# The softplus sum as two f32 identity products, evicted by ScalarE

**Profiler page.** How to read it: one execution, slowest core, us unless ns; L and a number is a source line. 1 busy time by engine, 2 the same in 40 slices (tenths; PEclk the granted TensorE clock), 3 DMA queues, 4 the chain that set the end, 5 groups by cost and what they waited for, 6 DMA issues and landing times.

```text
span 5473.0 us, 51815 instructions; the slowest of 8 cores (5416.8 to 5473.0 us)
## 1 busy us (share of the span) xinstructions
PE 3247.7 (59%) x10435; PEld 1197.2 (22%) x10640; DVE 4861.8 (89%) x2946; ACT 2810.0 (51%) x4280; POOL 3325.5 (61%) x1596
## 2 busy tenths in 40 slices
PE   3853564733564756557456475766766856733489
PEld 2311221300221312222122131222222312200133
DVE  3169999999999999999999999999999999999623
ACT  3545767745766644444576775445444444434211
POOL 3036767677767666666676766666666666677400
PEclk9975685955685978788668597777766778755678
DMA  7644657622444444444334344344443444421335
GB/s 89 137 129 90 106 139 93 146 56 60 83 119 73 125 110 104 119 106 108 91 79 123 75 126 108 106 119 113 106 111 104 114 110 104 111 53 48 89 129 166
DMA packets 299621, 571.55 MB, mean 104 GB/s; under 512 B 59504, under 2 KB 116720, under 8 KB 298672
## 3 DMA queue, kind: packets, MB, share of 16 engines
q1 hardware_dynamic: 298032, 551.43, 40.6%
q0 software_dynamic: 1280, 16.78, 2.8%
HBM read 502.31 MB, written 99.37 MB: 110 GB/s over the span
## 4 chain that ended last, share of the span: by engine, by line
DVE 46%; issue 22%; PE 13%; ACT 11%; DMA 4%; SPq 1%; POOL 1%; DVEq 1%; ACTq 0%; POOLq 0%
DVE hb L1770 36%; DVE wb L1752 6%; ACT pa L1418 5%; PE pg L803 4%; PE pa L941 1%; PE py L948 1%; PE pa L963 1%; ACT cy L1423 1%; DMA g_xsc<-nat 1%; POOL mb L1850 1%; DMA wst<-g_op 1%; PE pg L876 1%; PE pg L829 1%; DVE ba L1622 1%; PE pg L816 1%
## 5 line engine op out<-in xcount | busy, mean ns | idle before, releaser
L1850 POOL TENSOR_TENSOR mb<-hb,bcl 128x1024 bf16<-128x1024 f32 x1536 | 3264.9, 2126 | 1788.1 <-DVE wb L1752 1522.9
L1418 ACT ACTIVATE pa<-dtr,cols 128x1024 f32<-128x1024 f32 x1536 | 1713.5, 1116 | 1969.4 <-DVE hb L1770 1961.6
L1004 PE MATMUL py<-mb,sel 128*128 128x512 bf16 x3005 | 1186.7, 502 | 1447.1 <-POOL mb L1850 1367.6
L1770 DVE TENSOR_TENSOR_SCAN hb<-pa,cy,wb 128x1024 f32<-128x1024 f32 x768 | 1760.1, 2330 | 33.1 <-ACT pa L1418 28.9
L1770 DVE TENSOR_TENSOR_SCAN hb<-pa,wb 128x1024 f32<-128x1024 f32 x768 | 1709.2, 2268 | 42.7 <-ACT cy L1423 40.0
L1752 DVE TENSOR_TENSOR wb<-dur,bcl 128x3072 bf16<-128x3072 bf16 x512 | 931.5, 1819 | 12.2 <-DMA dur<-g_du 12.2
L1004 PEld LDWEIGHTS py<-mb,sel 128*128 128x128 bf16 x3072 | 274.8, 106 | 2287.3 <-issue 2206.6
L876 PE MATMUL pg<-ba,wst 128*128 128x512 bf16 x1501 | 459.3, 463 | 231.0 <-DVE fa L1615 161.8
L829 PE MATMUL pg<-ba,wst 128*128 128x512 bf16 x1250 | 324.4, 404 | 112.0 <-ACT fa L1309 101.8
L876 PEld LDWEIGHTS pg<-ba,wst 128*128 128x128 bf16 x1536 | 165.3, 113 | 517.7 <-issue 460.6
L889 PE MATMUL pg<-ba,wst 128*128 128x512 bf16 x752 | 226.9, 465 | 39.5 <-ACT fa L1354 37.2
(11 more groups left out here) (187 smaller groups left out, 2768.3 us busy)
## 6 DMA issues: line engine op xcount, KB each, us to landing
dtr<-g_dt SPq DMA_DIRECT2D x256, 512.0 KB
dur<-g_du SPq DMA_DIRECT2D x256, 256.0 KB
wst<-g_gu SPq DMA_DIRECT2D x128, 512.0 KB, 3.8
wst<-g_dn SPq DMA_DIRECT2D x64, 512.0 KB, 6.1
wst<-g_bcw SPq DMA_DIRECT2D x96, 256.0 KB, 4.0
fa<-x SPq DMA_DIRECT2D x32, 512.0 KB, 11.0
g_xn<-fa SPq DMA_DIRECT2D x32, 512.0 KB, 20.7
wst<-g_pw SPq DMA_DIRECT2D x64, 256.0 KB, 6.2
```

The costliest lines, as they stand in the source:

```text
L1004: i = t.matmul(out=sl(py, hf * 512, 512), lhsT=sl(sel, d8 * 128, 128), rhs=sl(mb, (J % 4) * TN + hf * 512, 512), start=first, stop=last, s ...
L1418: a.activation(out=sl(pa, (J % 2) * TN, TN), in_=sl(dtr, (dd % 3) * TN, TN), func=AF.Exp, scale=col(C_A + ti)).then_inc(s["exp"], 1)
L1770: v.tensor_tensor_scan(out=sl(hb, (J % 3) * TN, TN), data0=sl(pa, (J % 2) * TN, TN), data1=sl(wb, (g % 2) * 3072 + (j % 3) * TN, TN), init ...
L1850: g.tensor_tensor(out=sl(mb, (J % 4) * TN, TN), in0=sl(hb, (J % 3) * TN, TN), in1=sl(bcl, ((c % 2) * 12 + 6 + ti) * TN, TN), op=ALU.mult). ...
```

**Timings so far.**

- time, median of 3 runs: 5446.49 us (5435.32 to 5458.12)
- profiled execution: 5474.69 us; span of its slowest core 5473.0 us
- spans of the 8 cores: 5416.8 to 5473.0 us
- VectorE (DVE) busy: 4861.8 us, 89%
- GpSimd (POOL) busy: 3325.5 us, 61%
- TensorE (PE) busy: 3247.7 us, 59%; mean granted clock of that core 0.727
- ScalarE (ACT) busy: 2810.0 us, 51%
- first / last scan starts: 334.2 us / 5138.0 us

**Task.**

```python
u  = rmsnorm(xn); uc = conv1d(u, dw_kernel) + dw_bias; uc = uc @ pw_w.T + pw_b
xh = uc.reshape(b, l, heads, dh)
xp = einsum('blhd,kd->blhk', xh, x_proj_w)           # dt_x, B, C
dt = softplus(einsum('blhr,dr->blhd', dt_x, dt_proj_w) + dt_proj_b)
h  = exp(dt * A) * h + (dt * xh) * B                 # scan over time
y  = einsum('bhds,bhs->bhd', h, C)
x1 = xn + y @ out_proj_w.T + out_proj_b
s  = x1 + (silu(h2 @ gate_w.T) * (h2 @ up_w.T)) @ down_w.T    # h2 = rmsnorm(x1)
out = x + s * silu(ffn(xn))
```

**Modification.** The two parts SA and SR are no longer added on VectorE. TensorE multiplies each by the f32 identity into one bank of the shared pair, and ScalarE copies the bank into DTS. The 8 sums of a phase are new entries of the product sequence (`RSEQ`), sum j right behind product k = 2j + 3, so that a front phase has 68 products in place of 60 and the banks of the later ones shift. ScalarE takes the sum right after the eviction of product 2j + 3. VectorE keeps the product with xh, and the store of dt waits for ScalarE's copy.

```diff
@@ -176,7 +176,7 @@
             (("F", 7), 0), (("O", 2), 0), (("O", 3), 0), (("O", 4), 1170),
             (("O", 5), 0)]
     ORDER = [("F", 0), ("F", 1)] + [ph for ph, _ in PLAN]
-    NPROD = {"F": 60, "O": 57, "P": 16}
+    NPROD = {"F": 68, "O": 57, "P": 16}
     NLOAD = {"F": 28, "O": 40, "P": 0}
     LEN = {"F": 100, "O": 116, "P": 44}
     NT_ALL = NC * NJ
@@ -187,7 +187,15 @@
 
     def n_before(kind, ph):
         return sum(x[0] == kind for x in ORDER[:ORDER.index(ph)])
-    USES = {"F": [32 + o for o in range(28)],
+
+    RSEQ = []
+    for k in range(20):
+        RSEQ.append(("p", k))
+        if k % 2 == 1 and 3 <= k <= 17:
+            RSEQ.append(("s", (k - 3) // 2))
+    RI = {x: 40 + i for i, x in enumerate(RSEQ)}
+    USES = {"F": ([32 + o for o in range(8)]
+                  + [RI["p", k] for k in range(20)]),
             "O": ([o for o in range(8)] + [10 + 2 * o for o in range(16)]
                   + [41 + o for o in range(16)]), "P": []}
     Q0, W0, LOAD_USE = {}, {}, []
@@ -294,6 +302,9 @@
             _, k, g = live[0]
             at = next(g, None)
             live = live[1:] + ([] if at is None else [(at, k, g)])
+
+    def q_sum(u, i):
+        return Q0[("F", u)] + RI["s", i]
 
     def front_done(e, n):
         all_done(e, Q0[("F", n - 1)] + NPROD["F"])
@@ -457,7 +468,7 @@
 
     def q_dt_store(q, u, c, o0, j):
         n = 8 * u + j
-        q.wait_ge(s["dt"], n + 1)
+        done(q, q_sum(u, j))
         q.dma_start(out=AP(g_dt.tensor, (c * 8 + j) * 128 * TN + o0,
                            [[TN, 128], [1, TS]]),
                     in_=FA(DTS + (j % 4) * 512)
@@ -820,7 +831,7 @@
             ins.then_inc(s["mm"], 1)
         for kk in range(20):
             yield 73 + kk
-            q, w = q0 + 40 + kk, w0 + 8 + kk
+            q, w = q0 + RI["p", kk], w0 + 8 + kk
             t.wait_ge(s["ws%d" % (w % 4)], 16 * (w // 4 + 1))
             t_free(t, q)
             for k in range(8):
@@ -831,6 +842,16 @@
                                rhs=BA(XHB + k * 512), start=(k == 0),
                                stop=(k == 7))
             ins.then_inc(s["mm"], 1)
+            if kk % 2 == 1 and 3 <= kk <= 17:
+                i = (kk - 3) // 2
+                q, n = q0 + RI["s", i], 8 * u + i
+                t.wait_ge(s["sp"], 3 * n + 3)
+                t_free(t, q)
+                t.matmul(out=bank(q), lhsT=idf.ap(),
+                         rhs=FA(SA + (i % 2) * 512), start=True, stop=False)
+                t.matmul(out=bank(q), lhsT=idf.ap(),
+                         rhs=FA(SR + (i % 2) * 512), start=False, stop=True
+                         ).then_inc(s["mm"], 1)
 
     def t_out(t, u):
         q0 = Q0[("O", u)]
@@ -1279,7 +1300,7 @@
                          bias=col(C_PWB + o)).then_inc(s["ev%d" % (q % 2)], 1)
         for k in range(20):
             kind, i = mixed(k)
-            q = q0 + 40 + k
+            q = q0 + RI["p", k]
             yield 73 + k
             a.wait_ge(s["mm"], q + 1)
             if kind == "bc":
@@ -1292,6 +1313,16 @@
                 a.activation(out=sl(bcl, ((c % 2) * 12 + i) * TN + o0, TS),
                              in_=bank(q), func=AF.Copy
                              ).then_inc(s["ev%d" % (q % 2)], 1)
+                if k % 2 == 1 and 3 <= k <= 17:
+                    m = (k - 3) // 2
+                    q = q_sum(u, m)
+                    a.wait_ge(s["mm"], q + 1)
+                    if 8 * u + m >= 4:
+                        a.wait_ge(s["dt_st%d" % (m % 4)],
+                                  16 * ((8 * u + m) // 4))
+                        a.wait_ge(s["du"], 8 * u + m - 3)
+                    a.activation(out=FA(DTS + (m % 4) * 512), in_=bank(q),
+                                 func=AF.Copy).then_inc(s["ev%d" % (q % 2)], 1)
                 continue
             n = 8 * u + i
             sa, sr = FA(SA + (i % 2) * 512), FA(SR + (i % 2) * 512)
@@ -1299,7 +1330,7 @@
                 a.wait_ge(s["hpe"], 48)
                 a.wait_ge(s["hv3"], 16)
             if n >= 2:
-                a.wait_ge(s["dt"], n - 1)
+                a.wait_ge(s["mm"], q_sum((n - 2) // 8, (n - 2) % 8) + 1)
             a.activation(out=sa, in_=bank(q), func=AF.Abs,
                          bias=col(C_DTB + i)).then_inc(s["sp"], 1)
             a.wait_ge(s["sp"], 3 * n + 1)
@@ -1578,18 +1609,10 @@
     def v_rest(v, u):
         for j in range(8):
             n = 8 * u + j
-            yield 77 + 2 * j, True
-            v.wait_ge(s["sp"], 3 * n + 3)
-            if u == 0 and j == 0:
-                v.wait_ge(s["hpe"], 48)
+            yield 78 + 2 * j, True
+            done(v, q_sum(u, j))
             if n >= 4:
-                v.wait_ge(s["dt_st%d" % (j % 4)], 16 * (n // 4))
                 v.wait_ge(s["du_st%d" % (j % 4)], 16 * (n // 4))
-            v.tensor_tensor(out=FA(DTS + (j % 4) * 512),
-                            in0=FA(SA + (j % 2) * 512),
-                            in1=FA(SR + (j % 2) * 512), op=ALU.add
-                            ).then_inc(s["dt"], 1)
-            v.wait_ge(s["dt"], n + 1)
             v.tensor_tensor(out=BA(DUS + (j % 4) * 512),
                             in0=FA(DTS + (j % 4) * 512), in1=FA(XH + j * 512),
                             op=ALU.mult).then_inc(s["du"], 1)
@@ -1870,7 +1893,7 @@
         "c_ld xp_ld consts half a_exp acol r_mm r_ev e_dt e_bc ew_st "
         "pw_cast op_cast gu_cast dn_cast fw_ld0 fw_ld1 wq fq_st0 fq_st1 "
         "mm ev0 ev1 ws0 ws1 ws2 ws3 x_ld0 x_ld1 a_nat vq axq xn_st "
-        "xq_st halo xh sp dt du y_ld xn_ld0 xn_ld1 sq sq_mm rms h2 th "
+        "xq_st halo xh sp du y_ld xn_ld0 xn_ld1 sq sq_mm rms h2 th "
         "xq_ld xsc_ld zt og xt_ld0 xt_ld1 o_add o_st0 o_st1 rdt0 rdt1 rdt2 "
         "rdu0 rdu1 rdu2 exp w scan cy m ymm y_ev y_st xsc_st0 xsc_st1 dt_st0 "
         "dt_st1 dt_st2 dt_st3 du_st0 du_st1 du_st2 du_st3 kd "
```

**Effect.** Slower: a run takes 2.2% more time than it did.

The changed kernel takes 5563.1 us (median) against 5447.7 us before: a ratio of 1.0219, 95% interval 1.0165 to 1.0273, so it is slower by about 2.2%.

A forecast was written before the change was run, and what follows sets the result against it. VectorE was taken to set the loop's pace, with the lengthened TensorE-ScalarE ring making it wait: 5446 + 60 (loop) + 28 (ahead of the loop) = 5534 us, predicted as 5530 us, range 5475 to 5595 us.

The forecast's parts named there:

- a ring between TensorE and ScalarE: Sum j-1 stands behind product 2j+1, its bank frees only with Relu j, and product 2j+2 stands behind the sum.
- the 48 additions: VectorE additions removed inside the loop: worth 36 us, about 40 with the gap to the multiply behind each.
- an f32 identity product: On TensorE ahead of the next dt product: two records of 0.43 us each, 1.7 us for the four records.
- the turn from Relu to Relu: In the loop: from a mean of 6.7 us to 7.7 us at full clock, more at the lower clock level.
- ahead of the loop a turn grows by 1.7 us: A 4.17 us turn grows 1.7; sixteen make 27 us, the end of F1 some 5; 28 us taken in all.
- the loop grows by 60 us: VectorE waits 1.0 to 1.8 us over 48 turns, 50 to 85 us, the 40 us gain already used up; 60 taken.
- the lower clock: In the loop, the ring's turn takes more than 7.7 us when the clock is at its lower level.
- The ring term: ScalarE holds the decays behind the ring in order, so VectorE waits 1.0 to 1.8 us over 48 loop turns.
- The way to the other side: Sums fit TensorE's and ScalarE's loop slack: 40 us gained against 28 in front, about 5434 us; faster by over 0.5%: 0.05.

**Why the prediction was right, and which step was mis-sized.**

The prediction was 5530 us, within 5475 to 5595, slower with chance 0.85; measured were 5563 us, 2.2% over the kernel before. The main cause is the one it named: the sum sits between the Relu that frees its PSUM bank and the next dt product, in a ring between TensorE and ScalarE that ScalarE's in-order stream hands on to the scans. A turn of it, from one Relu to the next, took 6.8 us on average before and takes 7.5 us or more with the sum in it. Taking Relu right behind Abs, 1.9 us sooner, ahead of Exp and the decay, and changing nothing else, brought the changed kernel from 1.0219 to 0.9991 of the time before and took 86.7 us off its loop; the same reordering without the sums moved the loop by 1.6 us only.

- That VectorE sets the pace in the loop and that the 48 additions there are worth about 40 us: right. With Relu ahead of Exp and VectorE's multiply by xh moved three iterations back, all sums and copies still in place, the loop was 38.3 us shorter than before the change, 0.80 us for each addition.
- That an f32 identity product costs 0.86 us, two of them 1.7 us: right; they hold TensorE for 1.80 us with the gaps. The Trainium skill ("FP8 and Floating Point Precision", section TensorE Precision Notes) gives true FP32 four passes through the array; the trace agrees, with 0.86 us for an f32 product of 512 columns against 1.89 / 8 = 0.24 us for a bf16 one.
- That the turn from Relu to Relu becomes 7.7 us at full clock: near, 7.52 us where only the ring acts; the turn before was 6.8 and not 6.7 us.
- That ahead of the loop a turn grows by 1.7 us and the stretch by 28 us: right in kind. The turn went from 4.17 to 5.96 us (in six of the seven turns of a phase, as the first has no sum in it) and the first scan came 36.4 us later in the profiled executions. Of this 31 us lie behind F0's first Relu on core 0 (14.3 up to the same point of F1, 16.5 from there to the first scan). Two of the eight cores ran this stretch at a granted clock of 0.81, which is told below. In the run with only the multiply moved the first scan came 28.2 us later.
- That the loop grows by 60 us, from 1.0 to 1.8 us a turn: near in size (67.0 us), but not made up as it was argued, so that part of the agreement is luck. The whole growth was laid to the ring, with the lower clock for its upper end. The ring term was too large: with the multiply moved back, 285 of 288 turns with a sum were 7.43 to 7.53 us, and the loop was 24 us longer than before, 0.5 us for each of the 48 turns counted and not 1.0 to 1.8. What was missed is the consumer. VectorE's multiply waits for ScalarE's copy in an iteration that leaves it no room; behind the wait come the wb multiply (dt x B) and the scan that the next decay needs, and such a turn takes 9.5 us at full clock. The lower clock does come in, but behind these waits: TensorE stood still for 3.27 us in such a turn, and the next one, at a mean granted clock of 0.81, took 9.2 us. Moving the multiply three iterations back removed both kinds and gave 43 of the 67 us back. The prediction had the multiply in view only as work that stays.
- The way to the other side, that the sums fit into the slack, did not come about, but it was close by: with both edits to the order, and every product and copy of the change still in place, the loop was 38.3 us shorter than before the change.

The Trainium skill ("Perfetto Trace Analysis", section Optimizing Scalar/DVE Operations) says that with VectorE saturated, moving some work to ScalarE may make sense. By the sum of busy times this kernel was such a case; the trace shows that it paid in the loop only once the waits were cut (67.0 us lost as changed, 19.7 us gained with Relu ahead of Exp, 38.3 us with the multiply moved as well).

**What to carry to other kernels.**

When work moves off the bottleneck engine, cost the two places where it re-enters the order, not only its busy time: what has to be free before it can start (here a bank that Relu held over Exp and a decay), and how soon the bottleneck engine asks for the result. List the turn of each ring of buffers, wait by wait, and compare it with the pace of the bottleneck; here 7.5 us against 6.8 us was enough to lose. Here the cheapest cure was an order: read the shared bank to the end at once, and let the consumer come some iterations later (three in this kernel).

**What the runs showed of the hardware.**

TensorE's granted clock in the same stretch of the same program can differ from core to core, and it then decides the length of a stretch that TensorE bounds. From 210 to 300 us of the changed kernel, cores 0 and 6: length, busy time and (instructions) of PE, PEld, DVE, ACT and POOL, granted clock, DMA share, GB/s.

```profile
210.00:300.00 90.00, 86.17 (x298) 37.07 (x296) 5.54 (x8) 51.95 (x105) 0.00 (x0) 1.00 0.39 108
```

```profile
210.00:300.00 90.00, 88.91 (x242) 35.92 (x240) 5.54 (x8) 42.10 (x88) 0.00 (x0) 0.81 0.27 87
```

Core 0 was granted the full 2.4 GHz and ran 298 matmul records; core 6 was granted 0.81 in each of the nine slices of 10 us, between the full clock and the lower level, ran 242, and took 112.6 us from F0's first Relu to F1's where core 0 took 96.0. TensorE was busy nearly throughout on both, and in the 32 us ahead, from 160 to 192 us, it had been busy for 12.5 us on core 0 and 13.4 us on core 6, so its own idle time does not explain the difference; what does was not tried.
